# Two adapter layers: rank rows of both layers stacked per half, expert rows stacked apart, layer-0 rows picked from DRAM by GpSimd

## The chip, the cores and the metric

The kernel runs on one core of a Trainium2 chip. The metric is the device time of one execution in microseconds (us); lower is better. The engines are TensorE (PE in the profile, PEld for its weight loads), VectorE (DVE), ScalarE (ACT), GpSimd (POOL) and SyncE (SP), which here only issues DMAs.

## The reference

64 sequences of 64 tokens with 1024 features go through two layers. Each layer is a rank-16 adapter chosen per sequence, followed by a dense 1024 x 1024 product with a mixture of four rank-8 experts, added to the input.

```python
def cond(x, A, B, ids):                    # per-sequence adapter, rank 16
    return einsum('bnr,bor->bno', einsum('bni,bri->bnr', x, B[ids]), A[ids])

def ffn(x, W, b, ea, eb, router):          # 1024 x 1024 and 4 experts of rank 8
    z = einsum('bth,erh->bter', x, ea)
    alpha = softmax(x @ router.T + ..., axis=-1)      # layer 0 adds a bias and log(prior)
    return x @ W.T + b + 2 * einsum('bter,eor,bte->bto', z, eb, alpha)

x = x + ffn0(cond(x, A0, B0, id0))         # 8 adapters in the table of layer 0
x = x + ffn1(cond(x, A1, B1, id1))         # 64 adapters in the table of layer 1
```

All is float32. The adapter makes the input of the dense product a matrix of rank 16 per sequence, so A and W are multiplied together first, and only the rank coefficients meet the tokens.

## The kernel before

**Precision.** Each float32 operand is kept as two float32r parts, high (a ScalarE copy) and low (a subtraction on VectorE or GpSimd). `product` (L312 to L318) is three matmuls: high x high (L316), high x low (L317) and low x high (L318); `stacked` does the same with two (L323, L325). The ScalarE copies all have line L510, VectorE's subtractions L674, GpSimd's L907.

**Steps.** Eight steps of 8 sequences (512 tokens; two halves of 4 sequences, 256 tokens each). A step handles the tokens in `xraw[par]`, 8 tiles of 128 features x 512 tokens. Tokens and features are transposed: the result of a step is 8 tiles of 128 output features x 512 tokens in PSUM.

**Coefficients.** `project` (L339) multiplies x with the B rows of both layers into `ps_p`; VectorE masks it into `cm`, so that each sequence keeps its own rows. In each half 64 rows belong to layer 0 and 64 to layer 1 (`L0ROWS`, `L1ROWS`). A selection matmul (`sel`, L404) gathers the layer-0 rows by adapter number into `k1` (8 adapters x 16 ranks = 128 rows). The operand `m0s` (A0 times W0, 128 rows x 1024) is computed once at the start. For layer 1, `wide` (L410) computes A1 times W1 for the step's 8 sequences in three column parts; ScalarE (`wide_high`) and VectorE (`wide_low`) move it to `m1x`, where each half has its 64 rows. The other 64 rows of `m1x` hold the expert rows of both layers, the same in both halves; their coefficients are in `k2`, next to the layer-1 coefficients.

**Results.** Each of the 8 tiles is `from_layer0(m)` (`m0s` with `k1`, three matmuls of 512 columns) and, per half, `m1x` with `k2` (three matmuls of 256 columns). Three PSUM banks serve the tiles (five in the last step). VectorE adds bias and x (L893).

**Order on TensorE in a step.** `ps_h` and selection; `wide(0)`; transposes; `route(0)`; `wide(1)` and half of `wide(2)`; transposes of the layer-0 expert coefficients (`turn`, which waits for the softmax on VectorE); rest of `wide(2)`; the q product into `ps_s` (L316 to L318), which carries layer 0 into layer 1's coefficients; `project(g + 1, 0)`; `route(1)`, which waits for VectorE's chain on q; `project(g + 1, 1)`; `turn`; three tile starts `from_layer0`; then the tiles. In the last step there is no projection, and tile starts stand in its places (L480, L486).

**Order on the other engines.** ScalarE, in a step: `wide_high(0)`; copies of the transposes; x chunks 0 and 1 of the next step; softmax exponential; `wide_high(1)`; expert coefficients; x chunks 2 and 3; `wide_high(2)`; the second half of x; layer-1 coefficients; exponential; A rows (`split_a`). GpSimd (L927): the low parts of x chunks 0 to 3 of the first half and 0 and 2 of the second half, then of the A rows, which signals `a_lo`. SyncE (L288): when the A rows of the next step are split (`a_lo`), it gathers the adapters of the step after that with 16 DMAs, then stores the four result chunks and, behind each, reloads the freed x buffer:

```python
sp.wait_ge(a_lo, g + 2)
gather(picks, range(GROUP))
for i in range(CH):
    sp.wait_ge(d_out, KT * g + KC * (i + 1))
    sp.dma_start(out[...], xraw[par][...]).then_inc(stored[i], 16)
    if ahead and i > 0:
        sp.wait_ge(stored[i - 1], 16 * g + 16)
        load_x(g + 2, par, i - 1)
```

Behind the fourth store the fourth chunk is reloaded in the same way. Steps 0 to 5 gather and reload.

**Start.** SyncE loads W0 and W1 in chunks; TensorE computes `m0s`; the expert rows are loaded once into a spare slot of x (`rows_raw`), copied twice by ScalarE (`experts_high`) and subtracted twice by VectorE (`experts_low`) in the first step; the load of the last x chunk of step 1 waits for that (`rows_lo`, L285). GpSimd does W1's chunk 5 (L925).

Of the kernel before, what the change touches and what calls it, by code (L numbers as in the profile page):

```python
# [29 lines left out]
P = 128  # L30
# [25 lines left out]
POOL_CHUNK = 5  # L56
WIDE = D + FC
# [5 lines left out]
EPS = 1e-12  # L63

# [3 lines left out]
E0ROWS = (slice(HR_, HR_ + LR), slice(0, LR))  # L68
E1ROWS = (slice(HR_ + LR, P), slice(LR, 2 * LR))


def two_layer_adapter_lora(nc, x_in, id0_row, all_ids, a0, b0_tab, ab1_tab, w0, w1, exp0, exp0_rows,
                           exp1_in, exp1_rows, bias, identity, marks, out):
    with ExitStack() as ctx:
# [10 lines left out]
        def bank(name):  # L85
# [12 lines left out]
        m0s = split("m0s", [P, D])  # L98
        hr = sb("hr", [P, KT, 2, HC], F32R)
        m1x = split("m1x", [P, 2, D])  # L100
        k1 = split("k1", [P, TOK])
        k2 = split("k2", [P, TOK])
        c0s = split("c0s", [P, TOK])
        cm = sb("cm", [P, TOK])
        sel = sb("sel", [P, 2, P], F32R)
        hsb = sb("hsb", [P, 2, P])
        hb = hsb[:, 1, LR:LR + 1]
        hts = tuple(t[:, 0:P] for t in c0s)
        hls = split("hls", [P, 2, P])
        f0s = sb("f0s", [P, 2, FC], F32R)  # L110
        f1s = sb("f1s", [P, 2, 2, FC], F32R)
        lp = sb("lp", [P, TT * P + HR_])
# [11 lines left out]
        cb = sb("cb", [P, 2, EXP])  # L124
# [6 lines left out]
        zs = hsb[:].rearrange("p a n -> p (a n)")[:, 0:TT * FC].rearrange("p (j e c) -> p j e c", j=TT, e=EXP)  # L131
# [6 lines left out]
        exp0_raw = lp[:, 0:EXP * PACK].rearrange("p (e n) -> p e n", e=EXP)  # L138
# [25 lines left out]
        m0_done, m0_hi, m0_copy, m0_lo, m0t_done, m0t_hi, m0t_lo = (  # L164
            sem(n) for n in ("m0_done", "m0_hi", "m0_copy", "m0_lo", "m0t_done", "m0t_hi", "m0t_lo"))
# [48 lines left out]
        def _(sp):  # L214
# [42 lines left out]
            for k in range(KT):  # L257
# [8 lines left out]
                if k == 2:  # L266
                    sp.dma_start(exp1_raw.rearrange("p k c -> p (k c)"), exp1_in).then_inc(exp1_sem, 16)
                    sp.dma_start(bia[:], bias).then_inc(exp1_sem, 16)
                    picks = pick(1)
                if k == 6:  # L270
                    sp.wait_ge(w1_lo, 4)
                    for e, n in enumerate(experts):
                        r0 = E0ROWS[0].start + e * ER
                        sp.dma_start(rows_raw[r0:r0 + ER, :],
                                     exp0_rows[bass.ds(n, 1)].rearrange("a r o -> (a r) o")
                                     ).then_inc(rows_in, 16)
                    sp.dma_start(rows_raw[E1ROWS[0], :], exp1_rows).then_inc(rows_in, 16)
# [7 lines left out]
            sp.wait_ge(rows_lo, 2)  # L285
# [26 lines left out]
        def _(pe):  # L312
# [74 lines left out]
            pe.wait_ge(small_lo, 4)  # L387
            pe.wait_ge(init_done, 1)

            def body(g, par, last):  # L390
# [11 lines left out]
                for half in range(2):  # L402
                    cols = slice(half * HALF, (half + 1) * HALF)
                    pe.matmul(ps_s[:, cols], sel[:, half, :], c0s[0][:, cols], start=True, stop=False,  # L404
                              skip_group_check=True)
                    mm = pe.matmul(ps_s[:, cols], sel[:, half, :], c0s[1][:, cols], start=False, stop=True,
# [15 lines left out]

# [574 lines left out]
```

## Time and profile before

| | us |
|---|---|
| median of 3 runs (352.73 to 356.13) | 353.94 |
| the profiled execution | 354.41 |
| its span | 352.4 |
| TensorE busy | 316.0 (90%) |
| VectorE busy | 245.0 (70%) |
| ScalarE busy | 150.2 (43%) |
| GpSimd busy | 89.9 (26%) |
| DMA share of 16 engines | 48.5% |

The span is the time from the first to the last instruction of the profiled execution; its own time is 2.0 us longer. Busy shares are means over stretches that differ: a step of about 36 us has phases in which the DMAs stand still and others in which they are full. Matmuls overlap, so their pace is read from the distance of their starts.

### The profile page before, as it was taken

The numbers are of one execution on the slowest core, as the hardware profiler recorded it, in microseconds if no ns is written. First come the engines' busy times: TensorE is split into PE (matmuls) and PEld (weight loads), VectorE is DVE, ScalarE is ACT, GpSimd is POOL, SyncE is SP. The second block draws the span as 40 slices with busy tenths as digits, with TensorE's granted clock in tenths as the row PEclk, the third lists the DMA queues.
The fourth block names the chain that finished last, engine by engine and source line by source line (L and its number), as shares of the span: only waits on it lengthen the run. The fifth ranks groups of instructions, "written<-read, shape, count | busy, mean of one in ns | idle before, by whom it ended". The sixth has DMA issues, their size and how long they took to land.

```text
span 352.4 us, 6465 instructions
## 1 busy us (share of the span) xinstructions
PE 316.0 (90%) x2056; PEld 298.7 (85%) x2056; DVE 245.0 (70%) x496; ACT 150.2 (43%) x317; POOL 89.9 (26%) x61
## 2 busy tenths in 40 slices
PE   0956758979999899999999999999999999999975
PEld 0945648869999799999999999999999999999864
DVE  5914975797585966697678758785868487855554
ACT  5856833663065405560356135612562166204210
POOL 0014630184014500460036102620262025300000
PEclk9988858969999999999999999999999999999989
DMA  7899536711683068504870487037803790050005
GB/s 280 323 276 326 167 100 189 231 60 39 206 301 114 0 162 299 199 1 142 273 242 0 123 274 257 1 105 244 290 16 87 239 308 21 33 206 3 0 0 238
DMA packets 31525, 56.15 MB, mean 159 GB/s; under 512 B 3794, under 2 KB 21075, under 8 KB 31507
## 3 DMA queue, kind: packets, MB, share of 16 engines
q1 hardware_dynamic: 31506, 55.94, 48.5%
q8 instruction: 8, 0.13, 0.2%
q14 instruction: 11, 0.08, 0.1%
HBM read 39.15 MB, written 16.78 MB: 159 GB/s over the span
## 4 chain that ended last, share of the span: by engine, by line
PE 64%; DVE 14%; DMA 10%; ACT 5%; issue 4%; SPq 1%; POOL 1%; ACTq 0%; DVEq 0%
PE ps_d L316 15%; PE ps_d L318 14%; PE ps_d L317 14%; DMA xraw<-w 4%; PE ps_h L323 3%; DMA out<-xraw 3%; PE ps_p L316 3%; DMA xraw<-x_in 3%; PE ps_p L317 2%; PE ps_p L318 2%; DVE k_lo L674 2%; PE ps_t L437 2%; DVE ps_s L869 2%; PE ps_z L323 2%; ACT m1x_hi L510 1%
## 5 line engine op out<-in xcount | busy, mean ns | idle before, releaser
L907 POOL TENSOR_TENSOR xs_lo<-xraw,xs_hi 128x512 fp32r<-128x512 f32 x48 | 67.5, 1415 | 196.6 <-ACT xs_hi L510 196.4
L316 PE MATMUL ps_d<-w1s_hi,a1s_hi 128*128 128x384 f32 (+1 forms) x216 | 73.8, 342 | 9.7 <-DVE w1s_lo L674 9.7
L318 PE MATMUL ps_d<-w1s_hi,a1s_lo 128*128 128x384 f32 (+1 forms) x216 | 71.7, 332 | 0.0
L317 PE MATMUL ps_d<-w1s_lo,a1s_hi 128*128 128x384 f32 (+1 forms) x216 | 71.7, 332 | 0.0
L893 DVE SCALAR_TENSOR_TENSOR xraw<-ps_d,bsum,xraw 128x512 f32<-128x512 f32 x62 | 46.2, 749 | 27.4 <-PE ps_d L318 27.3
L316 PEld LDWEIGHTS ps_d<-w1s_hi,a1s_hi 128*128 128x128 f32 x216 | 42.6, 197 | 10.0 <-issue 8.6
L510 ACT ACTIVATE xs_hi<-xraw 128x512 fp32r<-128x512 f32 x64 | 38.7, 626 | 19.8 <-DMA xraw<-x_in 13.5
L316 PE MATMUL ps_p<-xs_hi,bst_hi 128*128 128x256 f32 x128 | 39.5, 309 | 5.4 <-DVE bst_lo L674 2.9
L317 PEld LDWEIGHTS ps_d<-w1s_lo,a1s_hi 128*128 128x128 f32 x216 | 42.4, 196 | 0.0
L318 PEld LDWEIGHTS ps_d<-w1s_hi,a1s_lo 128*128 128x128 f32 x216 | 42.3, 196 | 0.0
L317 PE MATMUL ps_p<-xs_lo,bst_hi 128*128 128x256 f32 x128 | 37.9, 296 | 0.0
L318 PE MATMUL ps_p<-xs_hi,bst_lo 128*128 128x256 f32 x128 | 37.8, 295 | 0.0
L510 ACT ACTIVATE hsb<-hsb 128x32 f32<-128x32 f32 x8 | 1.8, 230 | 83.3 <-DVE hsb L694 83.3
L316 PE MATMUL ps_d<-k_hi,m1x_hi 128*128 128x256 f32 x124 | 35.9, 289 | 1.4 <-DVE k_lo L674 1.4
L318 PE MATMUL ps_d<-k_hi,m1x_lo 128*128 128x256 f32 x124 | 35.4, 285 | 0.0
L317 PE MATMUL ps_d<-k_lo,m1x_hi 128*128 128x256 f32 x124 | 35.3, 285 | 0.0
L316 PEld LDWEIGHTS ps_p<-xs_hi,bst_hi 128*128 128x128 f32 x128 | 26.2, 205 | 7.1 <-DVE bst_lo L674 3.5
L674 DVE TENSOR_TENSOR m1x_lo<-ps_d,m1x_hi 64x384 fp32r<-64x384 f32 (+1 forms) x48 | 24.4, 509 | 5.9 <-ACT m1x_hi L510 5.1
L316 PEld LDWEIGHTS ps_d<-k_hi,m1x_hi 128*128 128x128 f32 x124 | 24.0, 194 | 3.6 <-DVE k_lo L674 1.6
L317 PEld LDWEIGHTS ps_p<-xs_lo,bst_hi 128*128 128x128 f32 x128 | 26.3, 206 | 0.0
L318 PEld LDWEIGHTS ps_p<-xs_hi,bst_lo 128*128 128x128 f32 x128 | 26.2, 205 | 0.0
L510 ACT ACTIVATE m1x_hi<-ps_d 64x384 fp32r<-64x384 f32 (+1 forms) x48 | 21.3, 443 | 11.0 <-PE ps_d L318 10.6
(154 smaller groups left out, 669.2 us busy)
## 6 DMA issues: line engine op xcount, KB each, us to landing
xraw<-x_in SPq DMA_DIRECT2D x32, 512.0 KB, 5.1
out<-xraw SPq DMA_DIRECT2D x32, 512.0 KB, 3.5
xraw<-w SPq DMA_DIRECT2D x16, 512.0 KB, 6.0
abraw<-ab_tab SPq DMA_DIRECT2D x64, 128.0 KB, 2.1
b0raw<-b_tab SPq DMA_DIRECT2D x64, 64.0 KB, 2.0
b0raw<-a SPq DMA_DIRECT2D x1, 512.0 KB, 3.7
lp<-exp SPq DMA_DIRECT2D x4, 69.0 KB, 7.5
cm<-exp_in SPq DMA_DIRECT2D x1, 144.0 KB, 6.3
```

The costliest lines, as they stand in the source:

```text
L316: pe.matmul(acc, lh, rh, start=first, stop=False, skip_group_check=True)
L317: pe.matmul(acc, lh, rl, start=False, stop=False, skip_group_check=True)
L318: return pe.matmul(acc, ll, rh, start=False, stop=final, skip_group_check=True)
L323: pe.matmul(acc, high, right.rearrange("p a n -> p (a n)"), start=first, stop=False, skip_group_check=True)
L437: mm = pe.transpose(ps_t[:, j * P:(j + 1) * P], lp[:, at:at + P], ident[:])
L510: return act.activation(dst, src, ACT.Copy)
L674: return dve.tensor_tensor(dst, whole, high.bitcast(F32), ALU.subtract)
L869: dve.scalar_tensor_tensor(out=ps_s[:, cols], in0=ps_s[:, cols], scalar=hb, in1=mark[:, 0:HALF], op0=ALU.add, op1=ALU.mult).then_inc(qm_do ...
L893: dve.scalar_tensor_tensor(out=xraw[par][:, m, :], in0=banks[m % len(banks)][:], scalar=bsum[:, m:m + 1], in1=xraw[par][:, m, :], op0=ALU. ...
L907: return pool.tensor_tensor(dst, whole, high.bitcast(F32), ALU.subtract)
```

## The change

`m0s`, `m1x`, `k2` and `c0s` go. Their place takes:

- `res`, 128 rows x 2 halves x (high, low) x 1024: in each half the 64 layer-1 rows, and in the other 64 rows the layer-0 rows of that half's 4 sequences. Its coefficients are `cf[par]`, which is the masked projection itself (layer-0 rows) with the layer-1 rows written over.
- `ew_hi`, `ew_lo` and `ce`: the expert rows apart, high coefficients in rows 0 to 63, low coefficients in rows 64 to 127, so that two matmuls of 512 columns do the work of a product.
- `m0_tab`, a table in DRAM of A0 times W0 by adapter. SyncE stores it once at the start (1 MB). In each step GpSimd picks the layer-0 rows of the 8 sequences with 8 DMAs (16 rows x 8 KB each), three behind the step's first wide product, five behind x chunk 1. TensorE waits for all eight behind `route(1)`.

A result tile is then, per half, three matmuls of 256 columns on `res`, and two of 512 on the expert rows. `k1` and the selection stay, for the routing of layer 0 and the q product. In the last step, the five tile starts stand together behind `route(1)`, since they need the layer-1 coefficients. The memset of `lp` moves to the start, and the expert rows are copied and subtracted once each.

```diff
+M0_EARLY = 3
+HT = slice(144, 144 + P)
-E0ROWS = (slice(HR_, HR_ + LR), slice(0, LR))
-E1ROWS = (slice(HR_ + LR, P), slice(LR, 2 * LR))
+EHIGH = (slice(0, LR), slice(LR, 2 * LR))
+ELOW = (slice(2 * LR, 3 * LR), slice(3 * LR, P))
...
+                if k == 3:
+                    sp.wait_ge(m0_lo, len(WIDE_PARTS))
+                    sp.dma_start(m0_tab[:].rearrange("a r h n -> (a r) h n"), res[:, 0, :, :].bitcast(F32)
+                                 ).then_inc(m0_kept, 16)
...
-            sp.wait_ge(rows_lo, 2)
+            sp.wait_ge(rows_lo, 1)
...
-                product(ps_s[:], part(hts, ALL, ALL), part(k1, ALL, ALL), True, False)
-                pe.wait_ge(l_lo, 4 * g + 2)
-                for half in range(2):
-                    cols = slice(half * HALF, (half + 1) * HALF)
-                    mm = product(ps_s[:, cols], part(hls, ALL, half, ALL), part(k2, ALL, cols), False, True)
+                product(ps_s[:], hts, part(k1, ALL, ALL), True, False)
+                pe.wait_ge(l_lo, 2 * g + 1)
+                pe.matmul(ps_s[:], hle[:, 0, :], ce[:], start=False, stop=False, skip_group_check=True)
+                pe.matmul(ps_s[:], hle[:, 1, :], ce[:], start=False, stop=True, skip_group_check=True
+                          ).then_inc(q_done, 1)
...
-                def from_layer0(m):
-                    product(banks[m % len(banks)][:], part(m0s, ALL, slice(m * P, (m + 1) * P)), part(k1, ALL, ALL),
-                            True, False)
+                def from_layers(m):
+                    pe.wait_ge(m1_lo, 6 * g + (2 if m < 3 else 6))
+                    for half in range(2):
+                        cols = slice(half * HALF, (half + 1) * HALF)
+                        product(banks[m % len(banks)][:, cols],
+                                (res[:, half, 0, m * P:(m + 1) * P], res[:, half, 1, m * P:(m + 1) * P]),
+                                part(coefs, ALL, cols), half == 0, False)
...
                 if last:
-                    start_results((0, 1, 3))
+                    pe.wait_ge(m0_picked, 16 * GROUP * (g + 1))
                 else:
                     project(g + 1, 0)
                 pe.wait_ge(f1_lo, 2 * g + 2)
-                route(1, k2, f1s)
+                route(1, coefs, f1s)
+                pe.wait_ge(m0_picked, 16 * GROUP * (g + 1))
                 if last:
-                    start_results((4, 2))
+                    start_results((0, 1, 3, 4, 2))
...
-                    for half in range(2):
-                        cols = slice(half * HALF, (half + 1) * HALF)
-                        mm = product(banks[m % len(banks)][:, cols], part(m1x, ALL, half, slice(m * P, (m + 1) * P)),
-                                     part(k2, ALL, cols), False, True)
+                    for w in (ew_hi, ew_lo):
+                        mm = pe.matmul(banks[m % len(banks)][:], w[:, m * P:(m + 1) * P], ce[:], start=False,
+                                       stop=w is ew_lo, skip_group_check=True)
...
+            def pick_m0(layer0, seqs):
+                for b in seqs:
+                    n0, half = layer0[b], b // HSEQ
+                    r0 = L0ROWS[half].start + (b % HSEQ) * RANK
+                    pool.dma_start(res[r0:r0 + RANK, half, :, :],
+                                   m0_tab[bass.ds(n0, 1)].rearrange("a r h n -> (a r) h n")).then_inc(m0_picked, 16)
...
+            pool.wait_ge(ids_in, 16)
+            pool.wait_ge(m0_kept, 16)
+            pick_m0(layer0_ids(0), range(GROUP))
             pool.wait_ge(w1_hi, POOL_CHUNK + 1)
...
             def body(g, par, last):
+                first = isinstance(g, int) and g == 0
+                if not first:
+                    layer0 = layer0_ids(g)
+                    pool.wait_ge(d_done, KT * g)
+                    pool.wait_ge(m1_done, 3 * g + 1)
+                    pick_m0(layer0, range(M0_EARLY))
                 if not last:
-                    split_x(g + 1, 1 - par, 0, range(CH))
+                    split_x(g + 1, 1 - par, 0, range(2))
+                if not first:
+                    pick_m0(layer0, range(M0_EARLY, GROUP))
+                if not last:
+                    split_x(g + 1, 1 - par, 0, range(2, CH))
                     split_x(g + 1, 1 - par, 1, (0, 2))
                     split_a(g + 1)
```

## Rows read from the trace of the kernel before

**Rows 1.** The page, chain that ended last, share of the span by engine.

```profile
PE 64%; DVE 14%; DMA 10%; ACT 5%; issue 4%; SPq 1%; POOL 1%; ACTq 0%; DVEq 0%
```

**Rows 2.** Timeline of TensorE, one result tile: start, us, engine, line, operation.

```profile
199.41 0.40 PE L316 MATMUL ps_d<-k_hi,m0s_hi 128*128 128x512 f32 x1
...
200.12 0.28 PE L316 MATMUL ps_d<-k_hi,m1x_hi 128*128 128x256 f32 x1
...
200.83 0.40 PE L316 MATMUL ps_d<-k_hi,m0s_hi 128*128 128x512 f32 x1
```

**Rows 3.** Timeline of SyncE: first gathers of four steps, first stores of one.

```profile
85.09 0.34 SPq L233 DMA_DIRECT2D b0raw<-b_tab  x1
...
122.87 0.36 SPq L233 DMA_DIRECT2D b0raw<-b_tab  x1
...
195.58 0.34 SPq L233 DMA_DIRECT2D b0raw<-b_tab  x1
...
203.92 0.96 SPq L296 DMA_DIRECT2D out<-xraw  x2
...
267.93 0.34 SPq L233 DMA_DIRECT2D b0raw<-b_tab  x1
```

**Rows 4.** Timeline of ScalarE; in brackets idle time before and what ended it.

```profile
112.19 0.63 ACT L510 ACTIVATE xs_hi<-xraw 128x512 fp32r<-128x512 f32 x1 [1.88 <-DMA xraw<-x_in]
...
212.03 0.99 ACT L510 ACTIVATE m1x_hi<-ps_d 64x384 fp32r<-64x384 f32 x2 [0.71 <-PE ps_d L318]
...
220.90 0.63 ACT L510 ACTIVATE xs_hi<-xraw 128x512 fp32r<-128x512 f32 x1 [0.57 <-DMA xraw<-x_in]
```

**Rows 5.** Timeline of TensorE: layer-1 routing begins, steps 1 and 6.

```profile
116.15 0.27 PE L323 MATMUL ps_z<-f1s,k_hi 128*128 128x72 f32 x1 [0.92 <-DVE k_lo L674]
...
298.04 0.27 PE L323 MATMUL ps_z<-f1s,k_hi 128*128 128x72 f32 x1 [0.31 <-DVE k_lo L674]
```

**Rows 6.** Busy time by window: PE, PEld, DVE, ACT, POOL, clock, DMA share, GB/s.

```profile
204.00:212.00 8.00, 8.00 (x56) 7.87 (x54) 5.08 (x9) 2.91 (x6) 0.00 (x0) 1.00 0.89 286
216.00:222.00 6.00, 6.00 (x38) 5.62 (x37) 3.67 (x12) 3.38 (x11) 2.65 (x3) 1.00 0.40 122
```

**Rows 7.** Timeline of GpSimd: third x chunk, and the A rows.

```profile
184.19 1.30 POOL L907 TENSOR_TENSOR xs_lo<-xraw,xs_hi 128x512 fp32r<-128x512 f32 x1 [3.35 <-ACT xs_hi L510]
...
192.98 2.41 POOL L907 TENSOR_TENSOR a1s_lo<-abraw,a1s_hi 128x1024 fp32r<-128x1024 f32 x1 [1.31 <-ACT a1s_hi L510]
```

**Rows 8.** Timeline of VectorE: one operation beside a busy and an idle GpSimd.

```profile
179.65 1.22 DVE L828 TENSOR_TENSOR lg<-lg,mx 128x16 f32<-128x16 f32 x1
...
324.21 0.17 DVE L828 TENSOR_TENSOR lg<-lg,mx 128x16 f32<-128x16 f32 x1
```

**Rows 9.** Timeline of VectorE in the first step.

```profile
63.16 0.54 DVE L777 MEMSET lp<- 128x576 f32 x1 [0.19 <-DVE cb L775]
...
67.27 2.48 DVE L674 TENSOR_TENSOR m1x_lo<-xraw,m1x_hi 64x1024 fp32r<-64x1024 f32 x2 [1.25 <-ACT m1x_hi L510]
```

**Rows 10.** Timeline of ScalarE in the first step.

```profile
65.09 2.14 ACT L510 ACTIVATE m1x_hi<-xraw 64x1024 fp32r<-64x1024 f32 x2
...
73.84 0.63 ACT L510 ACTIVATE xs_hi<-xraw 128x512 fp32r<-128x512 f32 x1 [1.33 <-DMA xraw<-x_in]
```

**Rows 11.** Timeline of TensorE at the start: last wait for W1.

```profile
59.18 0.45 PE L316 MATMUL ps_d<-w1s_hi,a1s_hi 128*128 128x384 f32 x1 [1.09 <-DVE w1s_lo L674]
```

**Rows 12.** Timeline of GpSimd at the start: its share of W1.

```profile
49.35 2.35 POOL L907 TENSOR_TENSOR w1s_lo<-xraw,w1s_hi 128x1024 fp32r<-128x1024 f32 x1 [4.96 <-ACT w1s_hi L510]
```

**Rows 13.** Timeline of TensorE in the last step.

```profile
333.23 0.27 PE L323 MATMUL ps_z<-f1s,k_hi 128*128 128x72 f32 x1 [0.23 <-DVE k_lo L674]
...
337.01 0.66 PE L437 MATMUL ps_t<-ident,lp 128*128 128x128 f32 x4 [1.16 <-DVE lp L845]
...
339.04 0.58 PE L316 MATMUL ps_d<-k_hi,m1x_hi 128*128 128x256 f32 x1 [1.38 <-DVE k_lo L674]
```

**Rows 14.** Busy time by window in the last step, columns as in the windows above.

```profile
339.00:342.00 3.00, 2.96 (x14) 2.96 (x15) 0.75 (x1) 0.00 (x0) 0.00 (x0) 0.50 0.00 0
```

More of the change, by code:

```diff
@@ L598, in experts_high @@
             def experts_high():
-                act.wait_ge(rows_in, 16 * (EXP + 1))
-                for half in range(2):
-                    copy(m1x[0][L0ROWS[half], half, :], rows_raw[L0ROWS[0], :]).then_inc(rows_hi, 1)
+                act.wait_ge(rows_in, 16 * 2 * (EXP + 1))
+                copy(ew_hi[:], rows_raw).then_inc(rows_hi, 1)
             def body(g, par, last):
@@ L617, in wide_high @@
                             copy(f1s[L1ROWS[half], half, 0, :], ps_d[at][L1ROWS[half], F_AT:F_AT + FC])
-                        copy(m1x[0][L1ROWS[half], half, cols.start:cols.start + width],
+                        copy(res[L1ROWS[half], half, 0, cols.start:cols.start + width],
                              ps_d[at][L1ROWS[half], 0:width]).then_inc(m1_hi, 1)
@@ L622, in coef_high @@
                     act.wait_ge(t_done, 2 * g + layer + 1)
-                    for half in range(2):
-                        rows, cols = (E0ROWS, E1ROWS)[layer][half], slice(half * HALF, (half + 1) * HALF)
-                        copy(k2[0][rows, cols], ps_t[rows, cols]).then_inc(l_hi, 1)
+                    copy(ce[EHIGH[layer], :], ps_t[EHIGH[layer], :]).then_inc(l_hi, 1)
                 def softmax_exp(layer):
@@ L629, in softmax_exp @@
                     act.activation(ex[:], lg[:], ACT.Exp).then_inc(exp_done, 1)
+                if first:
+                    act.wait_ge(m0_kept, 16)
                 wide_high(0)
                 act.wait_ge(ht_done, g + 1)
-                copy(hts[0][:], ps_t[:, 0:P]).then_inc(ht_hi, 1)
-                for half in range(2):
-                    rows = E0ROWS[half]
-                    copy(hls[0][rows, half, :], ps_t[rows, P:2 * P]).then_inc(ht_hi, 1)
+                copy(cf[1 - par][:, 0, HT], ps_t[:, 0:P]).then_inc(ht_hi, 1)
+                for rows in (EHIGH[0], ELOW[0]):
+                    copy(hle[rows, 0, :], ps_t[rows, P:2 * P]).then_inc(ht_hi, 1)
                 if not last and not first:
@@ L689, in h_to_sbuf @@
             def h_to_sbuf(g):
[L691 removed]
+                whole = misc[:, 0:2 * P]
                 dve.wait_ge(h_done, g + 1)
@@ L806, in coef_low @@
                 def coef_low(layer):
-                    for half in range(2):
-                        rows, cols = (E0ROWS, E1ROWS)[layer][half], slice(half * HALF, (half + 1) * HALF)
-                        dve.wait_ge(l_hi, 4 * g + 2 * layer + half + 1)
-                        low(k2[1][rows, cols], ps_t[rows, cols], k2[0][rows, cols]).then_inc(l_lo, 1)
+                    dve.wait_ge(l_hi, 2 * g + layer + 1)
+                    low(ce[ELOW[layer], :], ps_t[EHIGH[layer], :], ce[EHIGH[layer], :]).then_inc(l_lo, 1)
                 def softmax(layer):
@@ L850, in body @@
                 dve.wait_ge(ht_hi, 3 * g + 3)
-                low(hts[1][:], ps_t[:, 0:P], hts[0][:])
-                for half in range(2):
-                    rows = E0ROWS[half]
-                    ins = low(hls[1][rows, half, :], ps_t[rows, P:2 * P], hls[0][rows, half, :])
-                ins.then_inc(ht_lo, 1)
+                low(cf[1 - par][:, 1, HT], ps_t[:, 0:P], cf[1 - par][:, 0, HT])
+                low(hle[EHIGH[0], 1, :], ps_t[EHIGH[0], P:2 * P], hle[EHIGH[0], 0, :]).then_inc(ht_lo, 1)
                 if first:
```

117 lines of the change are left out of this document (63 added, 54 removed).

## The prediction, made before the changed kernel was run

> **What bounds the kernel now.** I read the chain that ended last first: TensorE holds 64% of it, and DMA, VectorE and ScalarE share most of the rest [rows 1]. That says "matmul-bound", and a change that removes matmuls should then be worth what it removes. A share over the whole span doesn't say which wait ends last inside one step, so I went on to the timelines of single engines. Five gathers mark five steps on SyncE's queue; the first of them start at 85.09, 122.87 and 195.58, and the last gather starts at 267.93 [rows 3]. From 122.87 to 267.93 four steps take 36.27 us each. TensorE is busy nearly all of such a step.
>
> Next to it runs a second loop that is almost as long, and it is the one to look at. SyncE gathers adapters (16 DMAs, 195.58 to 203.92, so 0.52 us each) and only then stores result chunks and reloads the freed x buffers [rows 3]. ScalarE waits for the last of those x chunks and starts to split it at 220.90, 25.3 us after the gather began [rows 4]. ScalarE and VectorE queue further work behind that split: the m1 copies, then the coefficients of layer 1, then TensorE's layer-1 routing, its softmax, and last GpSimd's split of the A rows, whose end at 195.39 (192.98 + 2.41) releases the next gather [rows 3, 7]. How long that takes when the chunk really is late is seen once in the trace, in step 1: split at 112.19 after 1.88 us of waiting, routing at 116.15 after an idle of TensorE [rows 4, 5], next gather at 122.87 [rows 3]. That is 4.0 + 6.7 = 10.7 us. So the loop of SyncE, the DMAs and ScalarE needs 25.3 + 10.7 = 36.0 us a step, and TensorE's 36.27 hides it by about 0.3 us. In step 1 it already shows: 85.09 to 122.87 is 37.8.
>
> **The change, part by part.** *Result tiles.* Before, a tile takes three matmuls of 512 columns (199.41 to 200.12, 0.237 each) and six of 256 (200.12 to 200.83, 0.118 each): 1.42 us [rows 2]. After, it takes six of 256 and two of 512: 1.18. That saves 0.237 on each of 64 tiles. *The q product* loses six of 256 and gains two of 512, 0.24 a step. Together 9 x 0.237 = 2.13 us a step and 17 us in the kernel; TensorE alone would need 36.27 - 2.13 = 34.1 a step.
>
> *Where it goes.* In the six steps that follow a gather (steps 1 to 6) TensorE would then wait for the loop of 36.0. Faster results don't shorten that loop: store 0 starts right behind the 16th gather, not behind a result, and the gather still starts behind the A split. So at most 0.3 us a step comes back there, and 1.8 more in step 1.
>
> *The picks' transfers.* Eight DMAs of 128 KB a step are new. After the change the end of the first wide product, which releases the first three, comes 1.9 us earlier against the gather: it was 212.0, 16.4 after it [rows 4], and becomes 14.5. At that time the DMA engines are 0.89 busy and move 286 GB/s, so 1 MB costs 3.1 us of them [rows 6]; three picks are 0.39 MB, 1.2 us of work for engines with nothing to spare, and I add that to the last x chunk. The other five come behind the second x chunk, where the share is 0.40 over 6 us [rows 6]: 3.6 us idle against 2.0 of work, so I count them at nothing, and at 2.0 if they meet the last chunk head on. Bounds of the term: 0 to 3.2, taken 1.2. The loop becomes 37.2.
>
> *The picks on GpSimd.* No row shows a DMA issued by GpSimd. Its cost on the engine lies between SyncE's 0.52 for an issue with a register address [rows 3] and one of GpSimd's own operations, 1.30 [rows 7]; less than nothing is excluded, since it is added work. I take 0.9, the middle. The Trainium skill (DMA: Bandwidth & Descriptors, Latency and other measured facts) states about 1 us to the first byte for a DMA that GpSimd issues; by that price the sum would be the same, and no run here shows it yet. Three picks at 0.9 fit ahead of the first x chunk. Five stand ahead of the split of the third chunk, in a gap that is 3.35 long now [rows 7]. The second chunk's split ended at 180.84, some 22 us after its gather, one step of 36.3 before 195.58; five picks, two splits of 1.3, the last six projection matmuls (0.7) and routing to gather (6.7) make 32.0 + 5p. That passes 37.2 only for p over 1.04, so at 0.9 it is covered; at 1.30 it is 38.5. The wait for the picks that TensorE gets ends around 22 + 5p + 2 = 28.5 after the gather and routing around 31.5, so it is covered too; behind it would be queued the second half of the projection. The eight register loads ahead of the picks fall into GpSimd's idle time between the A split and the wide product.
>
> *ScalarE and VectorE.* One copy of 512 columns instead of two of 256 for the expert coefficients, one subtraction less for the transposed rows: a few tenths, off the loop, counted at nothing.
>
> *Start.* The memset of lp (0.54 and a wait of 0.19) leaves the first softmax, the two subtractions over the expert rows (2.48) become one, the two copies (2.14) one [rows 9, 10]. The reload of the last x chunk waits for those subtractions, and ScalarE waits for it until 73.84 [rows 10]. It is released about 3.3 earlier; the softmax ahead of it only about 1.0 earlier. I take 2.2 off, between 1.0 and 3.3. The table's store (1 MB) goes out while the DMAs have room. GpSimd's eight first picks go ahead of its share of w1, which ended at 51.7 [rows 12]; with register loads and eight picks it ends near 57, and TensorE's last weight wait is at 59.18 [rows 11]. Covered; at 1.30 each it would end near 60 and cost about 1.5.
>
> *End.* Behind the last routing that follows a reload (298.04, [rows 5]) TensorE bounds again: results of step 6 give 1.9. In the last step, tile starts that filled the wait between q and routing now stand behind routing. Before, routing was at 333.23, the transposes waited until 337.01 and the expert part until 339.04 [rows 13]. After: routing ends near 333.9, five tile starts of six matmuls take 3.6 at full clock, so the transposes come at 337.5; then 2.0, five pairs of 512 (2.4) and three tiles (3.6) end near 345.5 against about 348.3: 2.8 less. The granted clock fell to 0.5 behind the idle stretch there [rows 14], and the idle stretch now comes earlier too; at half speed the fillers take 6.4 and the gain is gone. I take 1.7, between -0.5 and 2.8.
>
> *Sum.* Gather to gather, five steps: 5 x 37.2 = 186.0 against 182.84, +3.2. Last gather to routing: 25.3 + 1.2 + 4.0 = 30.5 against 30.1, +0.4. Start -2.2, end -1.9 - 1.7. Sum -2.2. The profiled execution took 354.41 with a span of 352.4, so 352.2; it lies 0.5 over the median of 353.94, within the spread of the runs.
>
> **The rivals.** *The picks cost the transfers nothing* (they fill gaps that the share hides): the loop stays at 36.0, six times 1.2 less, 345.0. For it: the share is 0.89, not 1. Against: they stand in the same engines as the stores that gate the last reload.
>
> *The loop is not rigid and TensorE still sets the step*: 72 x 0.237 = 17.1 and 2.2 at the start, less 1 for the lost filler, 336. For it: 64% of the chain is TensorE. Against: step 1.
>
> *The picks are slow on GpSimd, slower than before.* Its place is the gap ahead of the third x chunk, its price five picks a step, and it decides from p = 1.04. The mechanism is in the trace: a small VectorE operation that takes 0.17 alone took 1.22 while GpSimd worked [rows 8], so the two hold each other up, and a pick could be held in the same way. At 1.30 a pick: 6 x 1.3 + 1.5 more at the start, 361.5. The same time comes out if all eight transfers meet the last chunk (2.0 x 6, 364). The Trainium skill (SBUF — State Buffer, SBUF: two separate sides) warns of this very thing: descriptors of a DMA issued from GpSimd are not written while VectorE holds the port pair they share, and it advises issuing from ScalarE or SyncE instead. The rows show the lock only for tensor operations, and only VectorE waiting.
>
> **How the numbers follow.** The forecast (loop at about 37, 348 to 357) gets 0.45, free transfers 0.22, TensorE-bound 0.08, slow picks 0.25. Under 1% counts as no change, about what a measurement of this kernel can tell. Faster by over 1% is below 350.4: 0.22 + 0.08 and a quarter of the forecast, 0.42. Slower is above 357.5: 0.25. Same: 0.33. The range runs from 343, free transfers with the full gain at start and end, to 361, slow picks, and leaves out the TensorE-bound case and the worst of the last one. The forecast's own range is 348 to 357.
>
> **What would show it.** Right: tiles of 1.18 us on TensorE; gather to gather at 37 or more; TensorE idle ahead of routing or of the last projection chunk in steps 1 to 6; ScalarE waiting longer for x than before; picks of 0.5 to 1.1 on GpSimd. Wrong: gathers 34 apart (the reloads come earlier than the loop allows), or GpSimd's third x split later than ScalarE's by more than a microsecond (the picks themselves are the bound).

## The result, and the profile after

The changed kernel took 380.24 us (median of 10 runs, 372.9 to 385.78) against 353.64 (10 runs): a ratio of 1.0637, interval 1.0582 to 1.0692. It is slower, and outside the forecast's range of 343 to 361. Ratios here compare undisturbed executions alone, so a median can lie above what its ratio says, and the profiled execution of 380.24 lies 4 us above the 376.2 that this ratio gives. Its span is 378.6 against 352.4: 26.2 us to find.

Two marks cut a step, as in the prediction: G, the first gather on SyncE, and L, ScalarE's split of the last x chunk. SyncE's timeline of the changed kernel gives the G that answer to [rows 3] (start, duration, engine, line, operation):

```profile
92.80 0.35 SPq L239 DMA_DIRECT2D b0raw<-b_tab  x1
...
133.03 0.35 SPq L239 DMA_DIRECT2D b0raw<-b_tab  x1
...
213.43 0.34 SPq L239 DMA_DIRECT2D b0raw<-b_tab  x1
...
292.62 0.34 SPq L239 DMA_DIRECT2D b0raw<-b_tab  x1
```

The first G comes 7.7 us later than before (85.09), the five periods sum to 199.8 in place of 182.84, 17.0 more, and the rest, from the last G to the end of the span, is 86.0 in place of 84.5, 1.5 more. That is all 26.2. ScalarE's timeline of the changed kernel shows where the periods grew; in brackets stand its idle time ahead of a split and what ended it, to be read against [rows 4]:

```profile
122.34 0.63 ACT L530 ACTIVATE xs_hi<-xraw 128x512 fp32r<-128x512 f32 x1 [3.34 <-DMA xraw<-x_in]
...
163.58 0.63 ACT L530 ACTIVATE xs_hi<-xraw 128x512 fp32r<-128x512 f32 x1 [4.97 <-DMA xraw<-x_in]
...
202.76 0.63 ACT L530 ACTIVATE xs_hi<-xraw 128x512 fp32r<-128x512 f32 x1 [3.25 <-DMA xraw<-x_in]
...
241.77 0.63 ACT L530 ACTIVATE xs_hi<-xraw 128x512 fp32r<-128x512 f32 x1 [2.26 <-DMA xraw<-x_in]
```

G to L is 29.5 (92.80 to 122.34), then 30.5, 28.5, 28.3, 29.5 and 27.6: 29.0 on average, against 25.7 over the same six steps before. L to the next G is 10.7 every time (122.34 to 133.03). The wait is for x, and what is new beside x on the DMA engines is in part 3 and part 6 of the page (queue: packets, MB, share of 16 engines; transfer, KB each, median us to landing):

```profile
## 3 DMA queue, kind: packets, MB, share of 16 engines
q1 hardware_dynamic: 31762, 57.25, 48.4%
q0 software_dynamic: 2048, 8.39, 12.8%
...
xraw<-x_in SPq DMA_DIRECT2D x32, 512.0 KB, 6.3
...
res<-m_tab POOLq DMA_DIRECT2D x64, 128.0 KB, 6.1
```

The queue q0 holds the picks alone: 12.8% of 378.6 us for 8.39 MB, 5.8 us of all 16 engines per MB; q1 pays 3.2. Windows of the changed kernel while picks and reloads run together and after them, columns as in [rows 6]:

```profile
195.00:203.00 8.00, 8.00 (x52) 7.57 (x51) 5.15 (x15) 2.49 (x8) 5.11 (x8) 1.00 1.09 203
204.00:212.00 8.00, 6.01 (x35) 5.63 (x36) 6.46 (x13) 4.47 (x9) 4.46 (x4) 0.79 0.00 1
```

The engines are full (1.09; this count can pass 1) and move 203 GB/s, where before a share of 0.89 moved 286 [rows 6]; right behind, they stand idle. GpSimd itself has time (timeline of the changed kernel):

```profile
192.02 1.60 POOL L944 DMA_DIRECT2D res<-m_tab  x3 [17.96 <-PE ps_d L329]
...
196.38 2.44 POOL L944 DMA_DIRECT2D res<-m_tab  x5
199.60 1.29 POOL L919 TENSOR_TENSOR xs_lo<-xraw,xs_hi 128x512 fp32r<-128x512 f32 x1 [0.78 <-ACT xs_hi L530]
203.47 1.27 POOL L919 TENSOR_TENSOR xs_lo<-xraw,xs_hi 128x512 fp32r<-128x512 f32 x1 [2.58 <-ACT xs_hi L530]
```

A pick costs it 0.49, and its third and fourth splits wait for ScalarE, not the other way round. At the start, ScalarE's timeline of the changed kernel shows the last W1 chunk:

```profile
53.84 0.60 ACT L530 ACTIVATE k_hi<-ps_s 128x512 fp32r<-128x512 f32 x1 [1.78 <-PE ps_s L417]
63.56 1.06 ACT L530 ACTIVATE w1s_hi<-xraw 128x1024 fp32r<-128x1024 f32 x1 [9.12 <-DMA xraw<-w]
```

SyncE issued that load at 53.63, 4.1 us behind the last of GpSimd's first picks. It landed 9.9 later; before, the same load was issued at 53.41 and split at 56.81. TensorE's last weight wait ended at 65.93, not 59.18 [rows 11], as its timeline shows:

```profile
65.93 0.69 PE L327 MATMUL ps_d<-w1s_hi,a1s_hi 128*128 128x384 f32 x1 [6.32 <-DVE w1s_lo L692]
```

### The profile page after: what moved, and what is told of

The parts are those of the page before. It is cut to its first block, busy times and chain, and to the rows that moved or that the text cites. A ratio compares the mean times of both kernels' runs of the same rounds, so it can differ in the third digit from the quotient of the medians.

```text
span 378.6 us, 6637 instructions
## 1 busy us (share of the span) xinstructions
PE 316.9 (84%) x1960; PEld 298.7 (79%) x1960; DVE 246.0 (65%) x470; ACT 146.7 (39%) x300; POOL 116.4 (31%) x126
## 3 DMA queue, kind: packets, MB, share of 16 engines
q0 software_dynamic: 2048, 8.39, 12.8%
## 4 chain that ended last, share of the span: by engine, by line
PE 43%; DMA 27%; DVE 9%; issue 8%; ACT 5%; POOL 4%; SPq 4%; POOLq 0%; ACTq 0%
DMA out<-xraw 12%; DMA xraw<-x_in 9%; PE ps_d L327 7%; PE ps_d L329 7%; PE ps_d L328 7%; PE ps_d L520 6%; DMA xraw<-w 5%; PE ps_p L327 3%; POOL xs_lo L919 3%; PE ps_p L328 3%; PE ps_p L329 3%; DVE cf L692 2%; ACT xs_hi L530 2%; PE ps_h L334 2%; PE ps_z L334 2%
## 5 line engine op out<-in xcount | busy, mean ns | idle before, releaser
L919 POOL TENSOR_TENSOR xs_lo<-xraw,xs_hi 128x512 fp32r<-128x512 f32 x48 | 62.7, 1312 | 96.2 <-ACT xs_hi L530 96.2
L944 POOL DMA_DIRECT2D res<-m_tab x64 | 31.6, 497 | 120.2 <-PE ps_d L329 118.1
L327 PE MATMUL ps_p<-xs_hi,bst_hi 128*128 128x256 f32 x128 | 44.0, 344 | 15.2 <-POOL xs_lo L919 9.5
L327 PEld LDWEIGHTS ps_p<-xs_hi,bst_hi 128*128 128x128 f32 x128 | 29.7, 232 | 19.0 <-POOL xs_lo L919 11.4
L328 PE MATMUL ps_p<-xs_lo,bst_hi 128*128 128x256 f32 x128 | 41.3, 323 | 0.0
L327 PE MATMUL ps_d<-cf,res 128*128 128x256 f32 x124 | 36.5, 294 | 0.0
L328 PE MATMUL ps_d<-cf,res 128*128 128x256 f32 x124 | 35.2, 284 | 0.0
L329 PE MATMUL ps_d<-cf,res 128*128 128x256 f32 x124 | 35.1, 283 | 0.0
L692 DVE TENSOR_TENSOR res<-ps_d,res 64x384 fp32r<-64x384 f32 (+3 forms) x51 | 26.0, 509 | 13.2 <-ACT res L530 12.5
L328 PEld LDWEIGHTS ps_p<-xs_lo,bst_hi 128*128 128x128 f32 x128 | 29.8, 233 | 0.3
L329 PEld LDWEIGHTS ps_p<-xs_hi,bst_lo 128*128 128x128 f32 x128 | 29.8, 233 | 0.0
L692 DVE TENSOR_TENSOR cf<-cm,cf 64x256 fp32r<-64x256 f32 (+1 forms) x24 | 21.2, 884 | 12.9 <-ACT cf L530 12.7
```

The costliest lines, as they stand in the source:

```text
L327: pe.matmul(acc, lh, rh, start=first, stop=False, skip_group_check=True)
L328: pe.matmul(acc, lh, rl, start=False, stop=False, skip_group_check=True)
L329: return pe.matmul(acc, ll, rh, start=False, stop=final, skip_group_check=True)
L692: return dve.tensor_tensor(dst, whole, high.bitcast(F32), ALU.subtract)
L919: return pool.tensor_tensor(dst, whole, high.bitcast(F32), ALU.subtract)
L944: pool.dma_start(res[r0:r0 + RANK, half, :, :], m0_tab[bass.ds(n0, 1)].rearrange("a r h n -> (a r) h n")).then_inc(m0_picked, 16)
```

## The experiments

**No picks.** The picks of steps 1 to 7 are left out, so the layer-0 part of those steps uses the rows of step 0.

```diff
-                    pick_m0(layer0, range(M0_EARLY))
-                    pick_m0(layer0, range(M0_EARLY, GROUP))
-                pe.wait_ge(m0_picked, 16 * GROUP * (g + 1))
+                pe.wait_ge(m0_picked, 16 * GROUP)
```

> The picks of steps 1 to 7 are left out (the layer-0 rows of step 0 stay, so the layer-0 part of the later steps is not that of their sequences); those of step 0 stay where they are. If the loop gained 3 to 4 us a step from the picks' transfers alone, G to L goes back to 25.3 and the period between first gathers to about 36.0 to 36.3: the five periods sum to 180 to 182 in place of 199.8, and with the start still 7.7 late the time is 357 to 361. If the regrouped result tiles themselves or the clock lengthen the step, the periods stay above 38 and the time stays above 370.

Measured: 358.28, ratio 1.0122 (1.0041 to 1.0203). SyncE's timeline, first and last G:

```profile
93.59 0.35 SPq L239 DMA_DIRECT2D b0raw<-b_tab  x1
...
276.17 0.34 SPq L239 DMA_DIRECT2D b0raw<-b_tab  x1
```

The five periods sum to 182.6; G to L is 25.6 on average, and L to G 10.7. So all of the loop's loss is the picks, 3.4 us a step, and the regrouped tiles neither lengthen nor shorten it. From the last G to the end it takes 80.4, 4.0 less than before, where 3.2 less was forecast.

**Half the bytes.** In steps 1 to 7 a pick brings the high parts alone; the low parts stay those of step 0.

```diff
-                    pool.dma_start(res[r0:r0 + RANK, half, :, :],
-                                   m0_tab[bass.ds(n0, 1)]...
+                    pool.dma_start(res[r0:r0 + RANK, half, 0:1, :],
+                                   m0_tab[bass.ds(n0, 1), :, 0:1, :]...
```

> In steps 1 to 7 a pick brings only the high parts (16 rows of 4 KB; the low parts of the layer-0 rows stay those of step 0). If the price is the time that the DMA engines are held per byte, half the bytes give back half of the 3.4 us a step that the picks cost the loop: five periods near 191 in place of 199.8, time 366 to 371. If it is a price per pick, whatever it brings (issue, latency, descriptors), periods and time stay: 197 or more, 373 to 382.

Measured: 366.43, ratio 1.035 (1.0272 to 1.0428). The first G stands at 92.74 and the last at 283.08, 190.3 for five periods; G to L is 27.1 on average, so 1.5 of the 3.4 is left. The price goes with the bytes, not with the number of picks.

**The transfers alone.** A kernel of DMAs only, in stages that wait for one another.

```diff
+    for b in range(GROUP):     # 16 partitions: rows of 8 KB; 128 partitions: rows of 1 KB
+        eng.dma_start(res[b * RANK:(b + 1) * RANK, :, :], m0_tab[bass.ds(ids[b], 1)]...)
+        eng.dma_start(flat[:, b, :], m0_tab[bass.ds(ids[b], 1)]...)
```

> Transfers alone, nothing of the kernel is computed: 2 MB of x loads on SyncE, and the eight picks of 128 KB, one stage after the other: x alone; picks from GpSimd into 16 partitions each with the type changed to float32r, then without; from SyncE, from ScalarE into 16 partitions; into 128 partitions from GpSimd with and without the type change, from SyncE; then x together with four of these kinds of picks. Measured: busy time of the 16 DMA engines per MB. In the changed kernel the picks cost 5.8 us of all 16 engines per MB, the other queue 3.2. If it is the type change, the two stages with float32r stand near 6 and all others near 3, whatever the partitions. If it is the 16 partitions, every stage with 16 stands near 6 and those with 128 near 3, whatever the engine. If it is GpSimd's software queue, every GpSimd stage stands near 6 and the same picks from SyncE and ScalarE near 3. If only the collision with the x loads does it, all stages alone stand near 3 and those with x rise.

Windows of this kernel, one a stage, in the order of the text (VectorE, GpSimd, clock, DMA share, GB/s):

```profile
7.00:16.00 9.00, 0.00 (x0) 0.00 (x0) 1.00 0.67 233
16.00:26.80 10.80, 0.00 (x0) 4.03 (x8) 1.00 0.78 97
26.80:37.40 10.60, 0.00 (x0) 3.88 (x8) 1.00 0.69 100
37.40:47.70 10.30, 0.00 (x0) 0.00 (x0) 1.00 0.74 102
47.70:58.30 10.60, 0.00 (x0) 0.00 (x0) 1.00 0.70 99
58.30:65.30 7.00, 0.00 (x0) 4.25 (x8) 1.00 0.70 150
65.30:71.50 6.20, 0.00 (x0) 4.27 (x8) 1.00 0.53 169
71.50:77.50 6.00, 0.00 (x0) 0.00 (x0) 1.00 0.60 175
```

Share times length is the time of the 16 engines: 2 MB of x cost 6.0; eight picks (1.05 MB) into 16 partitions 8.4 with the type change, 7.3 without, 7.6 from SyncE, 7.4 from ScalarE; into 128 partitions 4.9 with it, 3.3 without, 3.6 from SyncE. Who issues hardly matters, the type change is worth 1.1 to 1.6, the 16 partitions double the price. Beside the x loads (stages whose windows are not shown) it is worse: x alone took 8.2 us, with the picks into 16 partitions 19.7 (GpSimd, type change), 17.2 (without) and 16.6 (from ScalarE), into 128 partitions 11.2.

**No type change.**

```diff
-                    pool.dma_start(res[r0:r0 + RANK, half, :, :],
+                    pool.dma_start(res[r0:r0 + RANK, half, :, :].bitcast(F32),
```

> The picks as they are, but the destination is named float32 like the table, so no transfer changes a type. If the type change makes the picks cost 5.8 us per MB, they fall to about 3.2, G to L by half of its excess to 27, the start's w1 load comes sooner, and the time is 362 to 370. If it is the 16 partitions or the software queue, the queue's price stays near 5.8 us per MB and the time at 373 to 386.

Measured: 378.56, ratio 1.0682 (1.0601 to 1.0763). The picks' queue falls from 12.8% to 11.7%, G to L stays at 29.0. The type change is no part of the loss that can be measured here.

**Which partitions.** DMAs only, again; first the number of partitions and of queues, then their place.

```diff
+    eng.dma_start(flat[0:parts, b * n:(b + 1) * n], ...)            # parts: 32, 64, 128
+    eng.dma_start(gaps[rows, :, 0:512], ...)                        # 16 neighbours, runs of 2 KB
+    eng.dma_start(res[b:P:GROUP, :], ...)                           # 16 partitions, 8 apart
+    eng.dma_start(res[:], m0_tab[:]...)                             # one transfer, 128 partitions
```

> Transfers alone again, nothing of the kernel is computed, no type changes. Eight picks of 128 KB from SyncE into 16, 32, 64 and 128 partitions; then the same eight into 16 partitions each, shared out over two queues (SyncE, ScalarE) and three (with GpSimd), so that different partitions are written at once; then 2 MB of x from SyncE with the picks from ScalarE into 16, 32, 64, 128 partitions. If the price is the number of partitions that one transfer writes, the engines' time falls from 7.5 us at 16 to 3.5 at 128 with 32 and 64 between, and shared over two or three queues the eight are through in 5 to 8 us, not 10.4. If it is the size of a packet (4 KB at 16 and 32, less beyond), 16 and 32 stand alike. If each DMA engine is simply slow on such rows, sharing them out over queues changes nothing.

Time of the engines for eight picks: 7.2 us at 16 partitions, 4.4 at 32, 3.5 at 64, 3.4 at 128. Shared over two queues, partitions 0 to 63 from one and 64 to 127 from the other, they cost 6.6 and were through in 10.1, over three 7.2 and 9.3, against 10.0 from one: sharing gives next to nothing.

> Transfers alone, nothing of the kernel is computed, no type changes. Eight picks from SyncE: into 16 neighbouring partitions as one run of 8 KB each, as two runs of 4 KB with a gap, as four runs of 2 KB with gaps; into 16 partitions that lie 8 apart, runs of 8 KB; the same 1 MB as one transfer into 128 partitions with runs of 8 KB; eight into 128 partitions with runs of 1 KB. Then each from ScalarE beside 2 MB of x from SyncE. If the length of a run sets the price, 16 partitions with 2 KB runs cost about 3.5 us of the engines, and 128 partitions with 8 KB runs about 7. If the number of partitions sets it, all forms with 16 cost about 7 and the one transfer into 128 about 3. If neighbouring partitions block one another, the 16 that lie 8 apart cost about 3.5 too.

Windows of this kernel: 16 neighbours with one run, four runs and two runs; 16 partitions 8 apart; one transfer; eight into 128 partitions. Then, beside x: neighbours, 8 apart, one transfer, and x alone:

```profile
7.00:16.80 9.80, 0.00 (x0) 0.00 (x0) 1.00 0.70 107
16.80:27.40 10.60, 0.00 (x0) 0.00 (x0) 1.00 0.71 99
27.40:37.30 9.90, 0.00 (x0) 0.00 (x0) 1.00 0.69 107
37.30:44.50 7.20, 0.00 (x0) 0.00 (x0) 1.00 0.50 146
44.50:49.30 4.80, 0.00 (x0) 0.00 (x0) 1.00 0.62 218
49.30:55.20 5.90, 0.00 (x0) 0.00 (x0) 1.00 0.62 178
55.20:75.00 19.80, 0.00 (x0) 0.00 (x0) 1.00 0.90 159
...
111.40:125.70 14.30, 0.00 (x0) 0.00 (x0) 1.00 0.83 220
125.70:136.40 10.70, 0.00 (x0) 0.00 (x0) 1.00 0.78 294
...
147.30:155.60 8.30, 0.00 (x0) 0.00 (x0) 1.00 0.72 253
```

Runs of 8, 4 and 2 KB cost the same (6.9, 6.8, 7.5 us of the engines), the same 16 rows 8 partitions apart half (3.6), one transfer 3.0. So in these kernels neighbouring partitions hold one another up, and neither the length of a run nor the queue does. The Trainium skill (SBUF — State Buffer, Door 1: The DMA port swizzle) says so: a transfer is as fast as the number of SBUF ports that its partitions reach; partitions 0 to 15 reach 4 of 16, 104 GB/s at 1 MB, and 64 neighbours no more than 32. The rows agree: 107 GB/s here, and 6.7 us for 32 partitions as against 6.8 for 64. For all 128 partitions the Trainium skill's table there has 328 GB/s at 1 MB. The rows stay below that: eight transfers took 6.4 us (164 GB/s), hardly less than into 64, and one took 4.8 (218 GB/s). The Trainium skill (SBUF — State Buffer, "Can I just issue two DMAs to hit both halves?") says that two transfers into different halves serialize, as the 10.1 us over two queues do. No version of the whole kernel with its rows 8 partitions apart was run, so what that would save in it is not shown.

**First picks behind W1.**

```diff
-            pick_m0(layer0_ids(0), range(GROUP))
             pool.wait_ge(w1_hi, POOL_CHUNK + 1)
             low(w1s[1][:, POOL_CHUNK, 0:D], ...).then_inc(w1_lo_pool, 1)
+            pool.wait_ge(w1_in[KT - 1], 16)
+            pick_m0(layer0_ids(0), range(GROUP))
```

> Step 0's eight picks are issued behind the landing of w1's last chunk instead of ahead of it. If they held that load back (9.9 us for 512 KB instead of 3.4), it lands by 57 again, wide(0) runs near 59, the first gather of the loop comes 5 to 8 us sooner than 92.8 and the time is 369 to 374. If the picks now meet the gather and the x loads of step 1 instead, the first gather stays near 92 and the time at 373 to 386.

Measured: median 375.58, ratio 1.0456 (1.036 to 1.0551). ScalarE's timeline:

```profile
57.70 1.06 ACT L530 ACTIVATE w1s_hi<-xraw 128x1024 fp32r<-128x1024 f32 x1 [2.56 <-DMA xraw<-w]
...
74.40 0.63 ACT L530 ACTIVATE xs_hi<-xraw 128x512 fp32r<-128x512 f32 x1 [6.04 <-DMA xraw<-x_in]
```

W1 lands in time, but now ScalarE waits 6.0 for step 1's first x chunk. G comes at 90.3, 2.5 sooner and not 5 to 8. This trace is of the longest of four executions (367.6 to 379.39), and the ratio stands for 369.6, inside the 369 to 374 of the first theory. So both theories have something for them: the picks delay the load that they meet, W1 or x. What the shorter executions gained, and where, no row shows.

**Picks from SyncE, behind the x reloads.** Four versions: right behind the last reload; behind its landing; the first picks too; and the ids loaded ahead of the wait. TensorE waits for the picks only ahead of the result tiles, and SyncE's picks change no type.

```diff
                     load_x(g + 2, par, CH - 1)
+                if not last:
+                    layer0 = values((g + 1) * GROUP, GROUP, ADAPT0)   # fourth version: here
+                    if ahead:                                         # from the second version on
+                        sp.wait_ge(x_in_sem[CH - 1], 16 * g + 48)
+                    pick_m0(layer0)
```

> The same picks for steps 1 to 7, 16 partitions each, all bytes, but issued by SyncE right behind the last x reload of the step before and waited for only ahead of the result tiles; step 0's picks stay. If it is only that the picks meet the x reloads, they now follow them: G to L 25 to 26, periods of 36.3 to 36.7 as without picks, time 355 to 362. If 1 MB into 16 partitions at a time takes so long that the result tiles or the next gather wait for it (8 picks alone took 10.4 us from issue to landing, and there are 10.7 from the last x split to the next gather), periods are 38 or more and the time is 366 to 378.

Measured: 375.75, ratio 1.0639 (1.0583 to 1.0696). The time is that of the second theory, its place is not: L to G is 10.7 and G to L 28.6. Picks issued behind the x chunk on the same queue still delay it while it is in flight; the next version, which differs by the wait alone, shows that.

> As the kernel before this one in the list, but SyncE first waits for the landing of the last x chunk. If the picks still slow the chunk when they are queued behind it, this one is 2 to 6 us faster than the one without the wait. If the queue keeps their order and the picks only need their 10 us, this one is slower by the landing time, up to 2 us a step, and TensorE shows a wait for the picks ahead of the result tiles.

Measured: 368.3, ratio 1.0451 (1.0382 to 1.052). G to L is 25.2, as without picks, but L to G is 12.5 on average over five steps. GpSimd's timeline and SyncE's in one step show why:

```profile
125.82 2.38 POOL L936 TENSOR_TENSOR a1s_lo<-abraw,a1s_hi 128x1024 fp32r<-128x1024 f32 x1 [2.62 <-ACT a1s_hi L547]
```

```profile
120.91 0.81 SPq L249 DMA_DIRECT2D res<-m_tab  x2
130.05 0.35 SPq L239 DMA_DIRECT2D b0raw<-b_tab  x1
```

The gather could start at 128.2; the program has SyncE load 24 ids between its last pick and the gather, from 121.7 to 130.05, some 0.35 each. That wait comes from where the loads stand, not from the transfers.

> As the kernel with the wait for the landing, and step 0's picks too: issued by SyncE behind the landing of the last x chunk of step 1, so neither w1's last chunk nor the x chunks of step 1 meet them. If the start's 7.7 us are the first picks, wherever they meet a load, the first gather of the loop comes at 84 to 87 and the time is 6 to 9 us under that of the kernel with the wait: 347 to 355. If the start's loss is the table's store or the five added loads of expert rows, the first gather stays at 90 or later.

Measured: 367.12, ratio 1.0364 (1.0291 to 1.0438). That misses the 347 to 355 that was expected. G comes at 86.55, 6.2 us sooner than in the changed kernel, so the start's loss is the first picks and not the table's store. Of what is left there, 3.7 are id loads again, since GpSimd's A split ended at 82.90. One period, the third, was 44.5.

> As the kernel in which SyncE issues all picks behind the landing of the last x chunk, but SyncE loads the eight ids of the picks into registers ahead of that wait and not between the picks and the next gather. There the gather no longer waited for GpSimd's A split in 5 of 6 steps: SyncE was still loading 24 ids, and L to G was 12.5 in place of 10.7. If that is all that is left of the loss, L to G is 10.7 again, periods 35.8 to 36.5, the first gather comes at 84 to 86 and the time is 344 to 351, below the kernel before. If the picks still in flight hold the gather or the result tiles back, L to G stays at 12 and the time at 355 to 367.

Measured: 356.59, ratio 1.0058 (1.0027 to 1.0089). That misses the expected 344 to 351 too. The first G is at 83.38; L to G is 10.65 again in three of five steps, and four periods are 36.9 to 37.1. The third was 42.0, in the step whose A split ended at 193.2 and whose gather came at 199.18.

**SyncE's steps written out.**

```diff
-            steps(sp, body, 3)
+            for g in range(STEPS):
+                body(g, g % 2, g == STEPS - 1)
```

> As the kernel with the ids loaded ahead, but SyncE's eight steps are written out instead of looped. In that kernel one period of five was 42.0 in place of 36.9, at the turn of SyncE's loop: the A split ended at 193.2, the gather came at 199.2, and SyncE shows no work in between. If the turn of the loop costs those 5 to 6 us there, all five periods are 36 to 37 and the time is 347 to 353, below the kernel before by about 1%. If the delay sits somewhere else (the picks still in flight, the ids), one period stays at 42 and the time at 354 to 359.

Measured: 348.34, ratio 0.9833 (0.9796 to 0.9871), the fastest of all. SyncE's timeline, first and last G:

```profile
82.39 0.35 SPq L239 DMA_DIRECT2D b0raw<-b_tab  x1
...
264.09 0.35 SPq L239 DMA_DIRECT2D b0raw<-b_tab  x1
```

That is 181.7 for five periods, and all five lie between 35.2 and 37.5.

> The kernel before, with nothing changed but SyncE's eight steps written out instead of looped. If the written-out steps give something by themselves, its periods fall below 36.2 and its time below 351: the gain of the last version over the kernel before would then be theirs in part. If they only mended a delay that the late picks brought with them, the time stays at 352 to 356 and all of the 1.7% is the regrouping with the picks out of the reloads' way.

Measured: 353.59, ratio 0.9997 (0.997 to 1.0024). Its first G is at 86.46 and its periods sum to 181.4, so two executions of nearly the same program differ by 1.4 us in each of these.

> The changed kernel, with nothing altered but SyncE's eight steps written out instead of looped; the picks stay on GpSimd in the middle of the step. If the turn of SyncE's loop is no part of its loss, G to L stays at 28 to 30 and the time at 373 to 384. If it is, the time falls below 370.

Measured: 381.25, ratio 1.0758 (1.0682 to 1.0834). Its trace has the three parts of the result again: the first G at 92.69, 200.0 for five periods, 86.2 from the last G to the end. Written out alone, SyncE's steps give nothing to the kernel before and mend nothing in the changed one. So I put the 1.7% down to the change with its picks out of the way, and take the writing out to give back only a delay that came with the late picks. The second half is argued: of the 8.3 us by which the writing out shortened the five periods (190.0 to 181.7), 4.5 lie in the long one, at the turn of SyncE's loop, and 3.8 in the four others. What SyncE does in those 6 us at the turn, and where the 3.8 come from, no row shows; that stays open. Against the kernel before with written-out steps, the last version gains 4.1 us up to the first G and 1.2 behind the last, and nothing in the loop (181.7 against 181.4).

## Why the prediction was wrong

**Right: the loop.** The loop of gather, reload and last x chunk sets the period, and freed TensorE time doesn't come back in it. L to G was forecast at 10.7 and is 10.65 to 10.7; without picks the periods sum to 182.6, against 182.84 before, though each step holds 2.1 us less of matmuls. The tiles cost what was said, 1.18 us for six matmuls of 256 columns and two of 512. This timeline of TensorE in the changed kernel, the answer to [rows 2], shows the first of six, the first pair behind them, and the next pair:

```profile
214.33 0.28 PE L327 MATMUL ps_d<-cf,res 128*128 128x256 f32 x1
...
215.05 0.39 PE L520 MATMUL ps_d<-ce,ew_hi 128*128 128x512 f32 x1
...
215.51 0.39 PE L520 MATMUL ps_d<-ce,ew_hi 128*128 128x512 f32 x1
```

The six take 0.72 up to the pair, and the pair takes 0.46.

**Wrong: the picks' transfers, the step that failed.** The term was 1.2 us a step, bounds 0 to 3.2, from a price of 3.1 us per MB that window 204 to 212 gave [rows 6]. It measured 3.4, past the upper bound. The price belonged to other transfers: a pick into 16 neighbouring partitions costs the engines 7 to 8 us per MB alone and 5.8 in the kernel's mean. Only three of eight picks were counted, the other five being given to a stretch with a share of 0.40. An estimate at 5.8 us per MB gives 2.3 us for three picks and 6.1 for eight, and the 3.4 lies between, so that count seems to have failed too: the reloads run on while the picks hold the engines (share 1.09). This half is not shown, as no run took away the three or the five alone. All eight at the old price would give 3.2, so the loop's loss alone does not tell a wrong price from a wrong count; the price is shown by the queue's share and by the kernels of transfers alone. The forecast put the rival in which all eight transfers meet the last chunk at 364, priced with the same 3.1. The Trainium skill's page that the prediction named for the port that VectorE and GpSimd share has the rule for the transfers a little further on (SBUF — State Buffer, Door 1: The DMA port swizzle). An estimate by its 104 GB/s is 10.1 us for the 1.05 MB of a step; 9.8 to 10.8 were measured with nothing beside them.

**Wrong: the start.** The first picks were called covered because GpSimd would be done by 57. GpSimd was done by 52; the transfers weren't counted. They held W1's last chunk (9.9 us to land) and gave +7.7 where -2.2 was forecast. With the first picks behind the reloads G comes at 83.38 and 82.39 in the last two versions, -1.7 and -2.7: the other terms of the start were right, as far as single executions tell.

**Wrong: the end.** Forecast from the last G: -3.2 (0.4 more to routing, 3.6 less behind it); measured +1.5, of which 1.4 lies ahead of the routing of step 6. It begins 31.55 after the last G in place of 30.1, by TensorE's timeline in the changed kernel (answer to [rows 5]):

```profile
324.17 0.27 PE L334 MATMUL ps_z<-f1s,cf 128*128 128x72 f32 x1 [0.94 <-DVE cf L692]
```

Behind it nothing was gained, 54.4 as before. Windows of TensorE in the changed kernel from that routing on (busy, clock, DMA share, GB/s) show why:

```profile
324.00:326.00 2.00, 1.83 (x10) 0.66 0.00 0
326.00:328.00 2.00, 2.00 (x12) 0.50 0.00 0
328.00:330.00 2.00, 2.00 (x11) 0.50 0.00 0
330.00:332.00 2.00, 2.00 (x14) 0.64 0.01 4
332.00:334.00 2.00, 2.00 (x18) 1.00 0.00 0
```

TensorE waited for the late x chunk, and then the granted clock went from 2.4 to 1.2 GHz for a while: 2 x (0.34 + 0.50 + 0.50 + 0.36) = 3.4 us of full-speed work lost, nearly the 3.6 that was forecast as gained. In the last version, with late picks and written-out steps, the windows from 292 to 318 have a clock of 1.00, and from its last G to the end it takes 81.9, 2.6 less than before. Even so the term was too large: behind that routing the gain is 1.7 there and 2.4 without picks, not 3.6. With the time from G to the routing 0.8 and 1.6 shorter, the totals of 2.6 and 4.0 less come near the forecast's 3.2 by luck. Inside the loop a stretch at a lower clock costs nothing that shows: the mean clock was 0.79 from 204 to 212, and L to G stayed at 10.7.

**Right: GpSimd is not the bound.** 0.49 a pick lies just below the bounds of 0.52 to 1.30. The slow-picks rival came out on its side (slower), with its mechanism wrong: neither GpSimd's time nor its queue, as ScalarE's and SyncE's picks cost the same.

**The free-transfer rival, 345,** comes nearest to the version with late picks and written-out steps, 348.34: a start of -2.7, a loop of 181.7 (five times 36.0 are 180) and an end of -2.6. The change is worth 1.7% there; in the changed kernel its transfers stood in the wrong place.

## What to carry to other kernels

Price a new transfer by a row of the same shape, partitions above all, never by what the engines move per MB in a full window; if the trace has no such row, that term's bound has to be wide. Ask of every transfer what else is in flight then: here the same 8 MB made the kernel 6.4% slower beside the reloads, and behind them, with SyncE's steps written out, they left it 1.7% faster than before. Issuing the picks later in the same queue wasn't enough; they had to wait for the landing of what they must not delay.

## What the runs showed of the hardware that was not expected

- Eight transfers of 128 KB into 16 neighbouring partitions ran at 107 GB/s, into 16 partitions 8 apart at 146, and the same 1 MB as one transfer into 128 at 218; beside 2 MB of x they added 11.5, 6.0 and 2.4 us to 8.3.
- Slow transfers also make the others slow: beside picks into 16 partitions x took 56.1% of 20.0 us, 11.2 us of the engines; beside picks into 128 it took 56.7% of 11.2 us, 6.4, and alone 6.0.
- A change of type from float32 to float32r in a transfer from GpSimd costs the engines 1.1 to 1.6 us for 1 MB alone, and nothing that the kernel's time shows.
- Loading an id into a register on SyncE costs about 0.35 us, by the 8.3 us that 24 of them took; these 24 between the picks and the gather cost the loop 1.8 a step.
